# Products of the identity at the ends and begins of TensorE's programs in a transformer chain on eight cores

## The chip, the cores and the metric

The kernel runs as one program on the eight NeuronCores of one Trainium2 chip. Each core computes its own rows of the result from its own copy of the inputs, and no core waits for another inside the kernel. The metric is the device time of the slowest core in microseconds (us). TensorE's clock has two levels, 2.4 GHz (1.00 in the profile's PEclk) and 1.2 GHz (0.50).

## The reference

`x` is 4 x 1024 tokens of 320 features, `ctx_768` is 4 x 64 context tokens of 192 features. Four layers follow each other (shortened):

```
x = L0(x, ctx)   # three softmax attentions to 16 context tokens each, 8 heads of 40, gated sum, W_out, + x
x = L1(x, ctx)   # x += attn(LN(x), LN(x));  x += attn(LN(x), ctx);  x += geglu(LN(x)); 20 heads of 16
                 #   with q, k, v and the attention weights rounded to 8 bits (steps from global maxima)
x = L2(x, ctx)   # the same three steps without rounding: self-attention, cross-attention, feed-forward
x = L3(x, ctx)   # x += attn(x, ctx)
def attn(x, ctx):
    q, k, v = heads(x @ Wq), heads(ctx @ Wk), heads(ctx @ Wv)
    return merge(softmax(q @ k.T * scale) @ v) @ Wo + bo
def geglu(x): a, g = split(x @ W1 + b1);  return a * gelu(g) @ W2 + b2
```

All arithmetic is fp32 except where values are rounded or split into bf16 parts.

## The kernel before

Because the rounding steps of L1 are maxima over the whole batch, every core computes L0, L1's self-attention and the score side of L1's cross-attention for all 32 tiles of 128 tokens. From there on it works on its own 8 tiles (`TB`), and behind L2's self-attention on its own 4 (`NO`).

The kernel is a row of programs, one `nc.Block()` each. In a block every engine has its own list of instructions: PE (TensorE), DVE (VectorE), ACT (ScalarE), POOL (GpSimd) and SP, which issues the DMAs. Inside a list the order is that of the code, and semaphores tie the lists together. Where a block ends, all engines meet; `Stage.__exit__` (L105) adds a small block in which POOL clears the stage's semaphores. So a block's successor starts when the last engine has arrived.

The blocks, in order, with the names of their tiles in the trace:

- `layer0` (tiles `l_...`): the last block runs `scores`, `turn` and `out` for 32 tiles on PE; its last instructions on PE are `out` (L344), on DVE the sums and norm statistics of the last tiles (L447, L449).
- `prepare_norm` (L453): ACT takes the roots of the variances (L458, with a table load), DVE their reciprocals (L463). PE has no instruction in it. It stands in front of each block below whose input goes through a layer norm.
- `project_qkv` (`s1q_`): DVE normalises a tile (L735), PE transposes it (L761), ACT applies gain and shift (L805), PE projects (L781, L787).
- `row_maxima`, `shift_rows`, `attend`, `exponentials`, `rounded_values` (`s1m_`, `s1s_`, `s1a_`, `k1s_`, `k1a_`): the long middle of the kernel, up to about 1980 us.
- `feed_forward` (`f_`), for 8 tiles, and further on again for 4: DVE normalises four tiles (L1757), PE transposes them (`turn`, L1690), ACT copies them with gain and shift (L1732, three per tile), then `up` (L1700, L1703) and, last on PE, `down` (L1716).
- `project_split` (`s2q_`): four tiles transposed at once (L603), then nine jobs of projections (L614); SP stores their bf16 parts to DRAM (L567) and the block ends when these have landed.
- `attend_float` (`s2a_`): first the values of four tiles (L2632, `ps_z`, one bank, each tile waits for ACT's copy of the one before, L2684), then the half-scores for the row maxima (L2590, waits for the loads of `qs` and `ks`), which DVE reduces (L2703), then the attention itself.
- `project_out` (`s2o_`): per tile DVE divides (L1508, L1510), PE projects (L1530), DVE adds (L1541).
- `cross_attention` (`k_`), twice, with a feed-forward between: four tiles normalised (L2180) or copied (L2178), transposed (L2077), copied by ACT, projected to queries (L2085), and then a pipeline of scores, softmax and products over four tiles.

The last calls of `program` (L2727) show the order of the end of the kernel: `project_out`, `cross_attention` (called the middle one below), `feed_forward`, `cross_attention` (the last one). The second has no `prepare_norm` ahead of it, nor has `attend_float`.

## Time and profile before

| | |
|---|---|
| median of 3 runs | 2615.58 us (2612.58 to 2618.04) |
| the profiled execution | 2610.52 us |
| its span on the slowest core (5) | 2608.7 us |
| spans of the eight cores | 2592.2 to 2608.7 us |
| PE busy | 2167.0 us, 83% of the span |
| DVE busy | 1872.5 us, 72% |
| ACT busy | 1729.3 us, 66% |

The shares are means over stages with different limits. Of the clock row of the page, `PEclk 8999965555555555579999999998558998897798`, each digit is a fortieth of the span: full clock is 9, half clock 5. Half clock stands over the row maxima (slices 7 to 17) and over the exponentials of L1's cross-attention (29 and 30). The joints between programs are too short for slices of 65 us; they are read from the timeline and from stretches cut at the joints.

### The profile page before, as it was taken

To read this page: it belongs to the slowest core of one execution; us is meant where nothing else is said; L and a number is where in the kernel's file an instruction comes from. 1 tells how busy PE (TensorE), PEld (TensorE's weight loads), DVE (VectorE), ACT (ScalarE), POOL (GpSimd) and SP (SyncE) were. 2 spreads that over 40 slices of the span, in tenths; PEclk is the share of its full clock that TensorE was granted. 3 is DMA by queue.
4 is the path that set the end of the run, shared out by engine and by line. 5 is a ranking of instruction groups with operands and counts; after the bars stand their busy time and mean duration, and the time that the engine had idled before them with its cause. 6 is when DMAs were issued, how large, how long until landed. Compare 5 with 4: busy or idle time off the path is not lost. (4 is left out here: it accounts for less than half of the span.)

```text
span 2608.7 us, 26204 instructions; the slowest of 8 cores (2592.2 to 2608.7 us)
## 1 busy us (share of the span) xinstructions
PE 2167.0 (83%) x8414; PEld 786.8 (30%) x8414; DVE 1872.5 (72%) x2698; ACT 1729.3 (66%) x2622; POOL 403.4 (15%) x389
## 2 busy tenths in 40 slices
PE   6989939999999999959899899986438988986796
PEld 4657721111111111112234343334013352222343
DVE  1973329999999999967899899985873123773414
ACT  2224419999999999979989999990953102562202
POOL 0210032111111340010010100101960013011001
PEclk8999965555555555579999999998558998897798
DMA  5121021221211221122222222210233005203000
GB/s 154 51 79 38 1 51 31 49 41 29 49 28 29 52 41 26 23 54 39 38 34 34 50 38 54 34 26 20 81 92 95 0 1 100 50 13 99 16 0 10
DMA packets 61791, 113.96 MB, mean 44 GB/s; under 512 B 14492, under 2 KB 46300, under 8 KB 56636
## 3 DMA queue, kind: packets, MB, share of 16 engines
q1 hardware_dynamic: 61656, 112.31, 20.3%
q8 instruction: 67, 1.10, 0.2%
q14 instruction: 68, 0.56, 0.1%
HBM read 78.22 MB, written 26.12 MB: 40 GB/s over the span
## 5 line engine op out<-in xcount | busy, mean ns | idle before, releaser
L973 PE MATMUL s1m_ps_rows<-s1m_mks,s1m_mqs 48*128 48x512 bf16 x1280 | 659.0, 617 | 103.5 <-DMA s1m_mks<-ints 39.5
L984 DVE TENSOR_REDUCE s1r_ntops<-s1m_ps_rows 128x1 f32<-128x1024 f32 x640 | 724.1, 1212 | 23.2 <-PE s1m_ps_rows L973 23.2
L990 ACT ACTIVATE s1m_ps_rows<-s1m_ps_rows,s1r_ntops 128x1024 f32<-128x1024 f32 x640 | 698.3, 1091 | 28.8 <-DVE s1r_ntops L984 28.8
L1363 ACT ACTIVATE s1a_w<-s1a_ps_keys 128x1024 f32<-128x1024 f32 x640 | 594.7, 1101 | 26.6 <-PE s1a_ps_keys L1261 21.6
L1378 DVE TENSOR_SCALAR s1a_wq<-s1a_w 128x1024 bf16<-128x1024 f32 x640 | 436.1, 708 | 71.2 <-ACT s1a_w L1363 68.1
L1261 PE MATMUL s1a_ps_keys<-s_arena 128*128 128x512 bf16 x1280 | 373.9, 386 | 26.0 <-ACT s1a_w L1363 16.2
L973 PEld LDWEIGHTS s1m_ps_rows<-s1m_mks,s1m_mqs 48*128 48x128 bf16 x1280 | 83.0, 108 | 679.0 <-ACT s1m_ps_rows L990 617.2
L1275 PE MATMUL s1a_ps_z<-s1a_wq,s1a_vs 128*32 128x512 bf16 x1280 | 128.1, 391 | 34.1 <-DVE s1a_zs L1384 21.3
L1261 PEld LDWEIGHTS s1a_ps_keys<-s_arena 128*128 128x128 bf16 x1280 | 91.8, 98 | 182.2 <-ACT s1a_w L1363 99.9
L2703 DVE TENSOR_REDUCE s2a_halves<-s2a_ps_m 128x1 f32<-128x512 f32 x160 | 102.1, 686 | 47.7 <-PE s2a_ps_m L2590 46.9
L990 ACT ACTIVATION_READ_ACCUMULATOR s1m_ps_rows<-s1m_ps_rows,s1r_ntops 128x1 f32 x640 | 124.3, 194 | 0.0
L1768 DVE SCALAR_TENSOR_TENSOR f_inner<-f_ps_a,w_b,f_act_g 128x512 f32<-128x512 f32 x30 | 22.5, 751 | 130.7 <-ACT f_act_g L1741 130.7
L2670 ACT ACTIVATE s2a_w<-s2a_ps_s 128x1024 f32<-128x1024 f32 x80 | 78.7, 1025 | 42.8 <-PE s2a_ps_s L2609 42.7
L1741 ACT ACTIVATE f_act_g<-f_ps_g,w_b 128x512 f32<-128x512 f32 x30 | 20.7, 690 | 121.2 <-PE f_ps_a L1703 121.2
L805 ACT ACTIVATE s1q_xT<-s1q_ps_t,s1x_shift,s1x_gain 128x128 f32<-128x128 f32 x96 | 37.1, 458 | 88.3 <-PE s1q_ps_t L761 88.3
L2323 PE MATMUL k1s_ps_s<-s_arena,k1s_q_int 128*128 128x512 bf16 (+1 forms) x96 | 43.4, 544 | 61.8 <-ACT k1s_q_int L2335 61.8
L916 POOL TENSOR_SCALAR s_arena<-s_arena,s_inv 128x1024 f32<-128x1024 f32 x19 | 21.1, 1113 | 428.1 <-DMA ints<-s1m_stage 418.5
L360 ACT ACTIVATE s_arena<-s_arena 128x384 f32<-128x384 f32 x32 | 16.8, 525 | 105.9 <-DVE s_arena L395 105.9
L1275 PEld LDWEIGHTS s1a_ps_z<-s1a_wq,s1a_vs 128*32 128x32 bf16 x1280 | 33.2, 92 | 173.8 <-issue 79.9
L781 PE MATMUL s1q_ps<-s1q_xT,s1x_wqk 128*128 128x256 f32 x320 | 79.2, 395 | 3.1 <-ACT s1q_xT L805 1.7
L2590 PE MATMUL s2a_ps_m<-s2a_ks,s2a_qs 96*128 96x512 bf16 x160 | 62.9, 424 | 15.3 <-DVE s2a_halves L2703 11.5
L735 DVE TENSOR_SCALAR s1q_xn<-s1x_X,meanvar,rstd 128x320 f32<-128x320 f32 x64 | 21.3, 377 | 75.1 <-PE s1q_ps_t L761 74.8
(300 smaller groups left out, 2899.5 us busy)
## 6 DMA issues: line engine op xcount, KB each, us to landing
s_arena<-ints SPq DMA_DIRECT2D x120, 128.0 KB, 10.5
ints<-s1m_stage SPq DMA_DIRECT2D x12, 768.0 KB, 6.9
s1m_mqs<-ints SPq DMA_DIRECT2D x60, 128.0 KB, 3.8
s1m_mks<-ints SPq DMA_DIRECT2D x60, 128.0 KB, 5.6
s1x_X<-in_x_dram SPq DMA_DIRECT2D x4, 1280.0 KB, 12.3
x<-s1x_X SPq DMA_DIRECT2D x4, 1280.0 KB, 10.2
s_arena<-s1a_zs SPq DMA_DIRECT2D x80, 64.0 KB, 2.3
exps<-k1s_e SPq DMA_DIRECT2D x8, 640.0 KB, 3.0
```

What stands on the lines that cost most here:

```text
L781: nc.tensor.matmul(out, left(slice(0, P), c), right(slice(0, P), c), start=c == 0, stop=False)
L973: last = nc.tensor.matmul(ps[:, m % 4, c * 512:(c + 1) * 512], qs[n % 2][:, h, t * P:(t + 1) * P], ks[n % 2][:, h, c * 512:(c + 1) * 512], ...
L984: dve.tensor_reduce(ntops[:, m:m + 1], ps[:, m % 4, :], AX_X, ALU.max, negate=True).then_inc(topped, 1)
L990: act.activation(ps[:, m % 4, :], ps[:, m % 4, :], ACT.Exp, bias=ntops[:, m:m + 1], accum_out=sums[:, m:m + 1]).then_inc(exped, 1)
L1261: last = nc.tensor.matmul(ps_s[:, m % SB, a * 512:(a + 1) * 512], ks[n % 2][:, h, kt * P:(kt + 1) * P], qs[n % 2][:, h, qh * 512:(qh + 1) ...
L1275: last = nc.tensor.matmul(ps_z[32 * h:32 * h + 32, :], vs[:, n % 2, h, kt, :], wq[:, (2 * step + h // 2) % 6, (h % 2) * 512:(h % 2 + 1) * ...
L1363: act.activation(w[:, n % 4, :], ps_s[:, n % SB, :], ACT.Exp).then_inc(exped, 1)
L1378: dve.tensor_scalar(wq[:, n % 6, :], w[:, n % 4, :], MAGIC, MAGIC, ALU.add, ALU.subtract).then_inc(rounded, 1)
L2323: last = nc.tensor.matmul(ps_s[:, n % 2, c * 512:c * 512 + nh * CK], q_int[0:kc, n % 2, c, :], kblk[0:kc, c, n // TB, 0:nh, :].rearrange(" ...
L2590: nc.tensor.matmul(ps_m[:, m % 2, :], qs[g % NB][0:nr, h, t * P:(t + 1) * P], ks[g % NB][0:nr, h, half * 512:(half + 1) * 512], start=True ...
L2670: act.activation(w[:, 2 * (kt % 2) + p, :], ps_s[:, p, :], ACT.Exp, scale=float(DH) ** -0.5).then_inc(exped, 1)
L2703: dve.tensor_reduce(halves[:, g % 2].rearrange("p n a -> p (n a)")[:, m:m + 1], ps_m[:, m % 2, :], AX_X, ALU.max).then_inc(h_topped, 1)
```

## The change

A function `keep_warm(nc, bank, count)` issues `count` products of the 128 x 128 bf16 identity with itself into a PSUM bank. No engine reads them, and each overwrites the one before. It is called in PE's list only:

| program | at its begin | at its end |
|---|---|---|
| `layer0` | | 64 |
| `project_qkv` | 16 | |
| `feed_forward` (twice) | 32 | 64 |
| `project_split` | 16 | 96 |
| `attend_float` | | 96, behind a wait for the last half maximum |
| `project_out` | | 32, behind a wait for three of the four additions |
| `cross_attention` (twice) | 16 | 48, the first time only |

Nothing else is changed, on any engine.

```diff
+def keep_warm(nc, bank, count):
+    for _ in range(count):
+        nc.tensor.matmul(bank[:, 0:P], nc.identb[:], nc.identb[:], start=True, stop=True)
...
@@ layer0, PE, behind the last out(n - 4)
+            keep_warm(nc, ps_t, 64)
@@ project_split, PE
+            keep_warm(nc, ps[:, 0, :], 16)
             pe.wait_ge(loaded, total)
             turn(0)
             for job in range(NJ):
                 product(job)
                 if job == 1:
                     turn(1)
+            keep_warm(nc, ps_x[:, 0, :], 96)
@@ project_qkv, PE
+            keep_warm(nc, ps[:, 0, :], 16)
             pe.wait_ge(weights.loaded, weights.total)
@@ project_out, PE, behind the last product
+            pe.wait_ge(added, NO - 1)
+            keep_warm(nc, ps_o[:, 0, :], 32)
@@ feed_forward, PE
+            keep_warm(nc, ps_o[:, 0, :], 32)
             pe.wait_ge(loaded, total)
             sweep(pe, turn, up, down)
+            keep_warm(nc, ps_g[:, 0, :], 64)
@@ cross_attention, PE
+            keep_warm(nc, ps_q, 16)
             pe.wait_ge(loaded, total)
...
             pipeline(NO, [(wo, 4), (e_turn, 2), (pv, 3), (scores, 0), (e_turn_rest, 2)])
+            if out is None:
+                keep_warm(nc, ps_q, 48)
@@ attend_float, PE, behind the last product
+            pe.wait_ge(h_topped, NM * NG)
+            keep_warm(nc, ps_m[:, 0, :], 96)
```

PE's instructions where layer 0 ends and the QKV projection begins; `ident` and `identb` are the identity in fp32 and bf16, `s1q_xn` the normalised tiles, and the lines of the changed kernel lie up to some 20 further down. Before:

```order
L344 MATMUL l_ps_o<-s_arena 128x320 x6
L287 UNCONDITIONAL_BRANCH
L753 UNCONDITIONAL_BRANCH
L761 MATMUL s1q_ps_t<-ident,s1q_xn 128x128 x6
L781 MATMUL s1q_ps<-s1q_xT,s1x_wqk 128x256 x8
```

and now:

```order
L351 MATMUL l_ps_o<-s_arena 128x320 x6
L133 MATMUL l_ps_t<-identb 128x128 x64
L294 UNCONDITIONAL_BRANCH
L763 UNCONDITIONAL_BRANCH
L133 MATMUL s1q_ps<-identb 128x128 x16
L771 MATMUL s1q_ps_t<-ident,s1q_xn 128x128 x6
L791 MATMUL s1q_ps<-s1q_xT,s1x_wqk 128x256 x8
```

Nothing has moved; 64 products stand ahead of the branch that leaves layer 0 and 16 ahead of the first transposes.

PE's instructions where the projections of the second self-attention (`s2q_`) end and its values (`s2a_ps_z`) begin. Before:

```order
L614 MATMUL s2q_ps_w<-s_xT,w_w 128x512 x6
L614 MATMUL s2q_ps_w<-s_xT,w_w 64x512 x3
L561 UNCONDITIONAL_BRANCH
L2581 UNCONDITIONAL_BRANCH
L2632 MATMUL s2a_ps_z<-w_wv,s_xT 128x320 x12
L2590 MATMUL s2a_ps_m<-s2a_ks,s2a_qs 128x512 x2
```

and now:

```order
L622 MATMUL s2q_ps_w<-s_xT,w_w 128x512 x6
L622 MATMUL s2q_ps_w<-s_xT,w_w 64x512 x3
L133 MATMUL s2q_ps_x<-identb 128x128 x96
L569 UNCONDITIONAL_BRANCH
L2599 UNCONDITIONAL_BRANCH
L2650 MATMUL s2a_ps_z<-w_wv,s_xT 128x320 x12
L2608 MATMUL s2a_ps_m<-s2a_ks,s2a_qs 128x512 x2
```

Here only the end of the earlier program has got products; the later one begins as before.

## Rows read from the trace of the kernel before

**Rows 1.** cores: us from first to last instruction, mean granted clock:

```profile
core 5: 2608.7 us, clock 0.780
core 6: 2606.7 us, clock 0.783
```

**Rows 2.** timeline: start us, us, engine, operation, tiles, count [idle before <- releaser]:

```profile
177.82 0.18 DVE L449 BATCH_NORM_AGGREGATE meanvar<-stats 128x2 f32<-128x6 f32 x1
...
183.18 1.25 DVE L735 TENSOR_SCALAR s1q_xn<-s1x_X,meanvar,rstd 128x320 f32<-128x320 f32 x4 [0.31 <-PEq L455]
...
183.99 1.51 PE L761 MATMUL s1q_ps_t<-ident,s1q_xn 128*128 128x128 f32 x6 [8.20 <-DVE s1q_xn L735]
```

**Rows 3.** stretches: length, busy us (count) of PE, PEld, DVE, ACT, POOL, clock, DMA share, GB/s:

```profile
180.40:187.00 6.60, 1.51 (x6) 1.13 (x6) 2.91 (x9) 3.64 (x8) 0.00 (x0) 0.50 0.46 154
1989.90:1995.90 6.00, 6.00 (x7) 2.51 (x8) 0.00 (x0) 1.23 (x1) 0.00 (x0) 0.50 0.02 7
2136.20:2142.80 6.60, 2.79 (x12) 2.24 (x12) 2.33 (x7) 2.14 (x3) 0.00 (x0) 0.50 0.01 2
2144.40:2150.40 6.00, 5.99 (x13) 2.00 (x13) 0.69 (x1) 0.60 (x1) 0.00 (x0) 1.00 0.00 0
2172.40:2176.90 4.50, 0.00 (x0) 0.00 (x0) 0.68 (x1) 1.71 (x3) 2.25 (x2) 1.00 0.49 175
2177.20:2179.80 2.60, 0.00 (x0) 0.00 (x0) 0.00 (x0) 0.00 (x0) 0.00 (x0) 0.50 0.28 65
2179.90:2196.80 16.90, 15.29 (x24) 6.71 (x24) 0.00 (x0) 1.31 (x3) 15.08 (x6) 0.50 0.92 137
2548.60:2552.40 3.80, 3.80 (x5) 1.26 (x5) 0.00 (x0) 0.89 (x2) 2.07 (x3) 0.50 0.00 0
```

**Rows 4.** timeline of core 5: values and half-scores begin:

```profile
2179.92 3.84 PE L2632 MATMUL s2a_ps_z<-w_wv,s_xT 128*128 128x320 f32 x6 [7.60 <-PEq L107]
...
2196.87 1.03 PE L2590 MATMUL s2a_ps_m<-s2a_ks,s2a_qs 96*128 96x512 bf16 x2
```

**Rows 5.** timeline of core 6, PE alone: the same two places:

```profile
2181.77 3.81 PE L2632 MATMUL s2a_ps_z<-w_wv,s_xT 128*128 128x320 f32 x6 [7.58 <-PEq L107]
...
2193.65 0.60 PE L2590 MATMUL s2a_ps_m<-s2a_ks,s2a_qs 96*128 96x512 bf16 x2 [0.26 <-DMA s2a_ks<-k_parts]
```

**Rows 6.** timeline, PE alone: ten bf16 transposes at either clock:

```profile
1948.85 1.25 PE L2399 MATMUL k1a_ps_p<-identb,k1a_wq 128*128 128x128 bf16 x10
...
1959.24 0.73 PE L2399 MATMUL k1a_ps_p<-identb,k1a_wq 128*128 128x128 bf16 x10
```

**Rows 7.** timeline: first feed-forward ends, self-attention 2 begins:

```profile
2133.96 0.18 DVE L449 BATCH_NORM_AGGREGATE meanvar<-stats 128x2 f32<-128x6 f32 x1
...
2138.76 1.52 DVE L577 TENSOR_SCALAR s2q_xn<-own_x,meanvar,rstd 128x320 f32<-128x320 f32 x4 [0.31 <-PEq L455]
...
2139.35 2.79 PE L603 MATMUL s2q_ps_x<-ident,s2q_xn 128*128 128x128 f32 x12 [8.14 <-DVE s2q_xn L577]
```

**Rows 8.** timeline: output projection ends, middle cross-attention begins:

```profile
2368.89 15.25 PE L1530 MATMUL s2o_ps_out<-s_wo,s_zT 128*128 128x320 f32 x24 [10.57 <-DVE s_zT L1510]
...
2385.70 0.18 DVE L449 BATCH_NORM_AGGREGATE meanvar<-stats 128x2 f32<-128x6 f32 x1
...
2389.89 3.42 DVE L2180 TENSOR_SCALAR k_xn<-own_x,meanvar,rstd 128x320 f32<-128x320 f32 x4 [0.31 <-PEq L455]
```

**Rows 9.** timeline: middle cross-attention ends, second feed-forward begins:

```profile
2455.23 0.18 DVE L449 BATCH_NORM_AGGREGATE meanvar<-stats 128x2 f32<-128x6 f32 x1
...
2460.75 1.51 PE L1690 MATMUL f_ps_t<-ident,f_xn 128*128 128x128 f32 x6 [7.08 <-DVE f_xn L1757]
```

**Rows 10.** timeline: first feed-forward begins:

```profile
1983.58 1.25 DVE L1757 TENSOR_SCALAR f_xn<-own_x,meanvar,rstd 128x320 f32<-128x320 f32 x4 [0.57 <-PEq L1679]
...
1984.39 1.51 PE L1690 MATMUL f_ps_t<-ident,f_xn 128*128 128x128 f32 x6 [6.68 <-DVE f_xn L1757]
```

**Rows 11.** timeline: last cross-attention begins:

```profile
2544.64 3.19 PE L2077 MATMUL k_ps_s<-ident,k_xn 128*128 128x128 f32 x12 [5.94 <-DVE k_xn L2178]
```

## The prediction

> **What bounds the kernel now.** I read the cores first, then the granted clock of TensorE (PE) at each joint between programs, then the instructions in order of time on both sides of each joint. The eight cores don't wait for each other, so the time is that of the slowest: core 5 at 2608.7 us, with core 6 only 2.0 us behind [rows 1]. The profiled execution took 2610.52 us, 1.8 us more than its span, and the median of the three runs shown is 2615.58 us. I make the sum in microseconds of core 5's span and add it to that median.
>
> The change touches none of the long stages. It adds work only where one program ends and another begins, so what has to be read there is who ends last, how long PE stands, and at which clock it comes back. After the first program (layer 0) PE ends at 175.79 (183.99 less 8.20 of idle), VectorE (DVE) at 178.00, and the next program's first transposes come at 183.99 [rows 2]. The clock is half from 180.4 on, at most 4.6 us after PE's last work; at the joint into the second self-attention it is full until 2176.9 and half from 2177.2, 4.6 to 4.9 us after PE ended at 2172.32 [rows 3, 4]. Between most of these programs stands a small one that takes the roots for the layer norm; PE has nothing in it, and its length is counted from the moment when the last engine has arrived.
>
> What half clock costs differs by joint. Most stages begin with a few us of PE at half clock: 6.0 us at the start of the first feed-forward, 3.8 us of the projections of the last cross-attention [rows 3]. The large one is the stage of values on core 5: at half clock the whole way, 16.9 us [rows 3], half-scores from 2196.87, 17.0 us after it began at 2179.92 [rows 4]. On core 6 the same work takes 11.9 us (2181.77 to 2193.65), and there its end waits for a transfer [rows 5]. So 5.1 us lie there, and whether a core gets them is already decided by chance now.
>
> **Price of one product.** The nearest rows are bf16 transposes of the same shape: ten in 1.25 us at half clock, the last of them some 0.31, so 0.104 us from start to start; ten in 0.73 at full clock, the last 0.22, so 0.057 us [rows 6]. 16, 32, 48, 64 and 96 products are then 0.9, 1.8, 2.7, 3.65 and 5.5 us at full clock, and 16 and 32 are 1.66 and 3.33 us at half clock.
>
> **Products at ends.** They run in order behind PE's last real product, and a program is over when the last engine has arrived. Layer 0: 175.79 + 3.65 = 179.45 against DVE's 178.00, so everything behind comes 1.45 us later. First feed-forward: PE ends at 2131.21 (2139.35 less 8.14), + 3.65 = 2134.86 against DVE's 2134.14: +0.7 [rows 7]; the second repeats the pattern: +0.7. Output projection of self-attention 2: PE ends at 2384.14 (2368.89 + 15.25) at half clock, + 3.33 = 2387.5 against 2385.88: +1.6; its added wait (three additions done) is met before the last product ends and costs nothing [rows 8]. Middle cross-attention: 2453.67 (2460.75 less 7.08) + 2.7 = 2456.4 against 2455.41: +1.0 [rows 9]; where a core is at half clock there, more. Behind the projections of self-attention 2 (96): 2172.32 + 5.5 = 2177.8; transfers run in the stretch from 2177.2 to 2179.8 while every engine stands [rows 3] and the next program starts at 2179.92, so this is covered. Behind its attention (96): PE stands 10.57 us before 2368.89, so 5.5 us are covered too [rows 8], and its added wait is for maxima long done. Ends: 5.45 us. Below, the cost would be nothing if an engine reported the end before its products were through; above, 2.5 us more if the clock is half at the middle cross-attention's end.
>
> **Products at begins.** They stand in front of PE's first transposes, which before waited only for DVE's first tile. First QKV projection: DVE starts at 183.18, transposes at 183.99; 16 products at half clock end at about 184.85: +0.85 [rows 2]. Self-attention 2: DVE at 2138.76, transposes 2139.35; 16 end at 2140.4: +1.05 [rows 7]. First feed-forward: PE is in the program by 1983.5 (DVE waited for it until 1983.58), transposes at 1984.39; 32 end at 1986.9: +2.5 [rows 10], and no step behind has room for it, since ScalarE's copies wait for these transposes and the first products for the copies. The second repeats it: +2.5, or 1.0 on a core whose clock has not fallen yet; I take 2.1. Middle cross-attention: four tiles take DVE 3.42 us from 2389.89, PE's 16 end at 2391.5, so only the first tile is late and the last is not: 0 [rows 8]; the last one likewise. Begins: 6.5 us. Costs together: 12.0 us.
>
> **What comes back.** It hangs on the idle that is left. With a norm program in between, the new idle is at least what that program takes: layer 0 to QKV 5.2 us (178.00 to 183.18), feed-forward to self-attention 2 4.6, into the middle cross-attention 4.0 (2385.88 to 2389.89), into the second feed-forward about 4.4 (2455.41 to 0.9 us ahead of 2460.75) [rows 2, 7 to 9]. These are as long as the idles after which the clock fell, or nearly, so I give them nothing for the ends. In two joints there is no norm program. Into the values: 2177.8 to 2179.92, 2.1 us. Into the last cross-attention: the transposes at 2544.64 stand 5.94 us behind PE's end at 2538.70 [rows 11]; products until 2542.35 and again from the program's begin leave 1.7 us. There I expect the clock to hold on most cores, not on all. Values: 5.1 us on a core like core 5, none on one like core 6; weight 0.65, 3.3 us. Last cross-attention: half of the 3.8 us of projections at half clock, 1.9, and 0.3 on the transposes; weight 0.75, 1.7 us. At the middle cross-attention 16 products and 12 transposes at half clock keep PE busy for almost all of the 4.5 us before its projections, so on some cores the clock will have risen by then: 1.9 by 0.45, 0.9 us. In the feed-forwards a clock that rises early falls again while PE waits for ScalarE's twelve copies, so nothing. The sum is 12.0 - 3.3 - 1.7 - 0.9 = +6.1 us: 2615.6 + 6.1 = **2621.7 us**, 0.23% slower. Core 6 speaks for it: it has no gain in the values and pays the rest, and would become the slowest.
>
> The transposes alone can raise the clock by the trace: on core 5 it was half until 2142.8 and full at 2144.4, with 12 fp32 transposes in between [rows 3, 7]. The Trainium skill, "TensorE: Matmul & The Clock Gate", Part 4, says that full clock doesn't engage for transposes, which don't count as busy in the same way. By it the middle cross-attention's 0.9 us would be gone and the forecast 2622.6; by the trace it stays.
>
> **Rivals.**
> (a) Faster: the clock holds through the norm programs as well. It decides between 4.0 and 4.9 us of idle: at one joint the clock was full for 4.6 us after the last work, which speaks for it, and at both it was half soon after, which speaks against [rows 3]. Then products cost full-clock prices (ends 3.95, begins 0.1 + 0.25 + 0.9 + 0.9, together 6.1) and the half-clock begins go: first feed-forward 3.0, values 5.1, output projection about 5 of its 15.25, and 1.9 each for QKV, the second feed-forward and both cross-attentions, if all begin like the last one: 20.7 in all. 2615.6 - 14.6 = 2601.
> (b) No difference: the costs stand, but both short joints and the middle cross-attention gain in full on every core, 9.2 us: +2.8, 2618.4; or the ends cost nothing because PE reports before its products are through (the change then hardly does what it says at ends): 2616.3.
> (c) Slower, with nothing back: the clock falls in the 2.1 and 1.7 us too. Against it: both are less than half of what was seen. +12.0: 2627.6.
> (d) Slower, with a dearer product. The rows show only ten in a row [rows 6]; if a long row spaces them by 0.081 us, 240 products at four full-clock ends cost 5.8 us more, the 96 before the values end at 2180.1 and hold their program up by about 1 us, but the clock surely holds there (-1.8): +11, 2627. The Trainium skill gives such a spacing in "TensorE: Matmul & The Clock Gate", section "Back-to-back issue gap": about 81 ns for a sustained stream of weight loads and products of 128 columns.
>
> **How the numbers follow.** Forecast 0.34, (a) 0.20, (b) 0.32, (c) 0.09, (d) 0.05. Slower by over 0.2% (5.2 us, about what a measurement of this kernel can tell from no change) is the forecast with (c) and (d), 0.48; within it (b), 0.32; faster (a), 0.20. The range goes from 2604, which takes in half of (a), to 2629 above (c) and (d).
>
> **What would show it.** In the changed kernel's profile: the next program after layer 0 about 1.4 us later behind PE's last product; transposes of the feed-forwards 3.3 us behind PE's entry; the granted clock at 1.00 in the first tile of values and in the last cross-attention's projections, and at 0.50 when QKV, both feed-forwards and the output projection begin. Full clock at these four would make me wrong towards (a); 0.50 in the values on most cores towards (c). If DVE still is the last to arrive at the ends, my 5.45 us were nothing.

## The result, and the profile after

| | before | after |
|---|---|---|
| median of 4 runs | 2615.66 us | 2630.43 us |
| ratio of the compared runs | | 1.0051 (95%: 1.0031 to 1.0070) |
| profiled execution | 2610.52 us | 2630.51 us |
| spans of the eight cores | 2592.2 to 2608.7 us | 2604.7 to 2628.7 us |
| mean of the eight spans | 2603.8 us | 2615.9 us |

The change makes the kernel 0.5% slower, some 13 us: slower, as forecast, but by about twice the forecast 6.1 us. The median lies 1.4 us above the range, the mean of the three compared runs (2628.7 us) at its upper edge. Executions in which the cores of one die (four of the eight) ran at a lower clock are left out of every comparison below, and the profile of one experiment (`begins_only`) is such an execution, so only its four other cores are used.

The cores of the changed kernel, as in [rows 1]:

```profile
core 3: 2604.7 us, clock 0.791
core 4: 2627.1 us, clock 0.782
core 5: 2628.7 us, clock 0.781
```

Between these two profiles the mean core got 12.1 us longer and the slowest 20.0. Over all compared runs the slowest got some 13 us longer; the 20.0 comes from a short execution before (2610.52) beside the longest one after (2630.51). Core 6, which the prediction made the slowest, has 2609.5 us and is among the short ones.

**The prices.** The timeline of core 5 where layer 0 ends and the QKV projection begins, which answers to [rows 2]:

```profile
178.41 3.74 PE L133 MATMUL l_ps_t<-identb 128*128 128x128 bf16 x64
...
180.61 0.18 DVE L457 BATCH_NORM_AGGREGATE meanvar<-stats 128x2 f32<-128x6 f32 x1
...
187.30 1.86 PE L133 MATMUL s1q_ps<-identb 128*128 128x128 bf16 x16 [5.15 <-PEq L463]
187.31 1.25 DVE L745 TENSOR_SCALAR s1q_xn<-s1x_X,meanvar,rstd 128x320 f32<-128x320 f32 x4 [0.31 <-PEq L463]
...
188.96 1.48 PE L771 MATMUL s1q_ps_t<-ident,s1q_xn 128*128 128x128 f32 x6
```

The 64 products take 3.74 us, 0.058 us each, and end at 182.15, 1.36 us behind DVE (180.79), and the small norm program starts that much later. Then DVE's first tile to PE's first transposes takes 1.65 us instead of 0.81. The begin of the first feed-forward, for [rows 10]; the ends of the output projection and of the middle cross-attention, for [rows 8, 9]:

```profile
1989.99 1.25 DVE L1772 TENSOR_SCALAR f_xn<-own_x,meanvar,rstd 128x320 f32<-128x320 f32 x4 [0.57 <-PEq L1692]
1990.17 3.57 PE L133 MATMUL f_ps_o<-identb 128*128 128x128 bf16 x32 [6.05 <-PEq L463]
...
1993.54 1.49 PE L1703 MATMUL f_ps_t<-ident,f_xn 128*128 128x128 f32 x6
...
2390.01 3.60 PE L133 MATMUL s2o_ps_out<-identb 128*128 128x128 bf16 x32
...
2391.64 0.18 DVE L457 BATCH_NORM_AGGREGATE meanvar<-stats 128x2 f32<-128x6 f32 x1
...
2461.76 4.93 PE L133 MATMUL k_ps_q<-identb 128*128 128x128 bf16 x48
...
2463.38 0.18 DVE L457 BATCH_NORM_AGGREGATE meanvar<-stats 128x2 f32<-128x6 f32 x1
```

From DVE's first tile to the transposes it is 3.55 us instead of 0.81. The output projection ends 1.8 us behind DVE; the middle cross-attention 3.1 us, since this core is at half clock there.

**The values.** PE on core 5 and on core 4 where the 96 products meet the values, for [rows 4]:

```profile
2185.64 5.53 PE L133 MATMUL s2q_ps_x<-identb 128*128 128x128 bf16 x96
2193.32 2.05 PE L2650 MATMUL s2a_ps_z<-w_wv,s_xT 128*128 128x320 f32 x6 [2.14 <-PEq L107]
```

```profile
2180.55 5.53 PE L133 MATMUL s2q_ps_x<-identb 128*128 128x128 bf16 x96
2188.23 3.83 PE L2650 MATMUL s2a_ps_z<-w_wv,s_xT 128*128 128x320 f32 x6 [2.14 <-PEq L107]
```

The products are covered and the idle that is left is 2.14 us, as forecast; one core came through it at full clock and one didn't. Core 5 in stretches, columns as in [rows 3]:

```profile
2001.00:2140.00 139.00, 139.00 (x438) 67.38 (x438) 23.74 (x45) 17.93 (x32) 6.77 (x8) 1.00 0.00 0
2148.50:2162.40 13.90, 11.64 (x24) 5.01 (x22) 2.21 (x5) 2.70 (x4) 0.00 (x0) 0.50 0.00 1
...
2193.30:2204.50 11.20, 8.28 (x24) 3.87 (x24) 0.00 (x0) 1.75 (x4) 11.03 (x4) 1.00 0.95 141
2374.80:2390.00 15.20, 15.17 (x24) 6.69 (x24) 6.00 (x13) 0.00 (x0) 0.00 (x0) 0.50 0.22 63
2562.00:2575.40 13.40, 11.39 (x24) 3.55 (x24) 1.94 (x2) 3.96 (x6) 2.60 (x4) 1.00 0.00 0
...
2602.70:2628.70 26.00, 17.65 (x70) 9.09 (x70) 5.51 (x8) 2.76 (x9) 0.00 (x0) 0.50 0.06 20
```

The values (2193.3) and the queries of the last cross-attention (2562.0) are at full clock, as hoped. But transposes and projections of self-attention 2 are at half clock for 13.9 us, where before, on this core, full clock came at most 5.0 us behind the first transposes [rows 3, 7]; and the kernel's last 26 us are at half clock. The first of these two holds for most cores: full clock came 13.8 to 14.1 us behind these transposes on six of eight, where before it came first after 3.0 to 3.5 us on five and after 8.6 to 9.4 on three. From the first projection to the values that makes 39.7 to 39.9 us instead of 35.5 to 38.8.

The mean of the eight cores, stretch by stretch, from the first instructions of the stages in all timelines:

| stretch | forecast | measured |
|---|---|---|
| start to QKV projection | +2.3 | +3.3 |
| QKV projection to first feed-forward's products | +2.5 | +1.8 |
| to projections of self-attention 2 | +1.75 | +0.2 |
| these projections, to the values | 0 | +2.1 |
| values, to the half-scores | -3.3 | -1.2 |
| half-scores, to the output projection | 0 | -0.2 |
| to the queries of the middle cross-attention | +0.7 | +0.6 |
| to the second feed-forward's products | +3.1 | +3.5 |
| to the last cross-attention | +0.7 | 0.0 |
| last cross-attention | -1.7 | +2.0 |
| sum | +6.1 | +12.1 |

Each row compares one profile with one profile, and stretches that no edit touches differ between profiles too: from the kernel before, layer 0 by up to 1.0 us in the mean of the cores, the values by up to 2.0. Measured at the joint itself the first row is as forecast: from DVE's last norm statistics of layer 0 to the first QKV transposes it is 5.98 us before and 8.18 after, +2.2 on every core. The rest of the +3.3 lies inside layer 0, whose work is unchanged. The same measure gives +1.7 at the begin of self-attention 2 (forecast 1.75) and +4.4 at the begin of the second feed-forward (forecast 3.1): three cores came to the end of the middle cross-attention at half clock.

### The profile page after: what moved, and what is told of

It is laid out like the page before. It is cut to its first block and busy times, and to the rows that moved or that the text cites. A ratio compares the mean times of both kernels' runs of the same rounds, so it can differ in the third digit from the quotient of the medians.

```text
span 2628.7 us, 27388 instructions; the slowest of 8 cores (2604.7 to 2628.7 us)
## 1 busy us (share of the span) xinstructions
PE 2213.5 (84%) x9006; PEld 830.5 (32%) x9006; DVE 1873.0 (71%) x2698; ACT 1727.9 (66%) x2622; POOL 405.3 (15%) x389
## 5 line engine op out<-in xcount | busy, mean ns | idle before, releaser
L984 PE MATMUL s1m_ps_rows<-s1m_mks,s1m_mqs 48*128 48x512 bf16 x1280 | 658.9, 617 | 103.7 <-DMA s1m_mks<-ints 39.7
L1272 PE MATMUL s1a_ps_keys<-s_arena 128*128 128x512 bf16 x1280 | 376.9, 389 | 24.6 <-ACT s1a_w L1374 15.1
L2341 PE MATMUL k1s_ps_s<-s_arena,k1s_q_int 128*128 128x512 bf16 (+1 forms) x96 | 43.4, 545 | 61.6 <-ACT k1s_q_int L2353 61.6
## 6 DMA issues: line engine op xcount, KB each, us to landing
s_arena<-ints SPq DMA_DIRECT2D x120, 128.0 KB, 10.2
s1x_X<-in_x_dram SPq DMA_DIRECT2D x4, 1280.0 KB, 13.8
```

Of the source, the lines that this page charges most:

```text
L984: last = nc.tensor.matmul(ps[:, m % 4, c * 512:(c + 1) * 512], qs[n % 2][:, h, t * P:(t + 1) * P], ks[n % 2][:, h, c * 512:(c + 1) * 512], ...
L1272: last = nc.tensor.matmul(ps_s[:, m % SB, a * 512:(a + 1) * 512], ks[n % 2][:, h, kt * P:(kt + 1) * P], qs[n % 2][:, h, qh * 512:(qh + 1) ...
L2341: last = nc.tensor.matmul(ps_s[:, n % 2, c * 512:c * 512 + nh * CK], q_int[0:kc, n % 2, c, :], kblk[0:kc, c, n // TB, 0:nh, :].rearrange(" ...
```

## The experiments

Two theories to begin with. A: the sum of the prediction, each product costs what it delays and gives back half clock behind it. B: what counts is at which moment PE's clock falls and rises in the sparse stages (those in which PE often waits), and the products move that moment. Each kernel was timed in five rounds beside the kernel before. "Mean core" is the mean of the eight spans over the compared runs, against that of the kernel before in the same rounds (2603.0 to 2605.4 us).

| kernel | ratio (95%) | mean core |
|---|---|---|
| `ends_only` | 1.0039 (1.0024 to 1.0054) | +10.5 us |
| `begins_only` | 1.0044 (1.0030 to 1.0057) | +10.8 |
| `front_only` | 1.0034 (1.0013 to 1.0056) | +8.6 |
| `short_joints` | 1.0004 (0.9977 to 1.0030) | +2.6 |
| `k3_begin` | 1.0003 (0.9993 to 1.0014) | +1.1 |
| `rest_without_k3` | 1.0075 (1.0055 to 1.0096) | +15.1 |
| `ff_begins` | 1.0037 (1.0023 to 1.0051) | +8.6 |
| `fill_pipeline` | 1.0008 (0.9996 to 1.0019) | 0.0 |
| `k3_later` | 1.0014 (0.9987 to 1.0041) | +3.1 |
| `one_hole` | 0.9976 (0.9955 to 0.9997) | -4.2 |
| `values_and_out` | 0.9961 (0.9935 to 0.9987) | -5.1 |
| `fills_together` | 0.9963 (0.9950 to 0.9975) | -9.3 |

### The change in parts

`ends_only`: the changed kernel without the six calls at begins.

```diff
-            keep_warm(nc, ps[:, 0, :], 16)
-            keep_warm(nc, ps[:, 0, :], 16)
-            keep_warm(nc, ps_o[:, 0, :], 32)
-            keep_warm(nc, ps_q, 16)
```

> The 464 products at the seven ends stay, those at the begins are gone. Theory A, the sum of the prediction: ends cost 5.45 us, the values give back 3.3 and the last cross-attention some 1.5 (its idle is 2.3 us instead of 1.7): +0.7 us, a ratio of 1.000 to 1.001. Theory B, that a large part of the changed kernel's time is the clock's phase inside the two cross-attentions (in its profile the stretch from the middle cross-attention's queries to the second feed-forward is 3.8 us longer in the mean of the eight cores, and the last pipeline 2.2 us, 6.6 on four of them), and that these follow from PE coming into them already busy: the last pipeline is again 66.7 us on some cores, and the time is +5 us or more, ratio 1.002 or above.

`begins_only`: only those four lines (six calls), nothing at ends.

> The products at the six begins stay, those at the ends are gone. Theory A: 0.85 (QKV) + 1.05 (self-attention 2) + 2.5 and 2.1 (feed-forwards) = 6.5 us of cost, 0.9 back at the middle cross-attention: +5.6 us, ratio 1.002. In the changed kernel's profile the clock was up at the first transposes of the first feed-forward on four cores, so that the begin there cost 1.5 to 2 us and not 2.5: then +4.5. Theory B: the queries of both cross-attentions begin at full clock on some cores, and where they do the pipeline behind them is 5 us longer: +8 us or more, ratio 1.003.

`front_only`: both, but nothing from the output projection of self-attention 2 on.

```diff
-            pe.wait_ge(added, NO - 1)
-            keep_warm(nc, ps_o[:, 0, :], 32)
-            keep_warm(nc, ps_o[:, 0, :], 32)
+            keep_warm(nc, ps_o[:, 0, :], 32 if tiles == TB else 0)
-            keep_warm(nc, ps_g[:, 0, :], 64)
+            keep_warm(nc, ps_g[:, 0, :], 64 if tiles == TB else 0)
-            keep_warm(nc, ps_q, 16)
-            if out is None:
-                keep_warm(nc, ps_q, 48)
```

> Everything ahead of the output projection of self-attention 2 as in the changed kernel; the products from there on (32, 16, 48, 32, 64, 16) are gone. Theory A: costs 1.45 + 0.85 + 0.7 + 1.05 + 2.5, gain 3.3 in the values: +3.2 us, ratio 1.001, and what is missing to the changed kernel, some 10 us of 13 to 15, is the rear part. Theory B says the same of the sum, but places it: from the queries of the middle cross-attention to the second feed-forward some 64 to 65 us in the mean of the cores as before, and the last pipeline 60 us on seven of eight. If instead the time stays at +10 us or more, the rear part is innocent and the cost lies ahead of it.

`short_joints`: against the kernel before, only the two joints without a norm program.

```diff
+            keep_warm(nc, ps_x[:, 0, :], 96)
+            keep_warm(nc, ps_g[:, 0, :], 0 if tiles == TB else 64)
+            keep_warm(nc, ps_q, 0 if out is None else 16)
```

> Only the two joints that have no norm program between them keep their products: 96 at the end of the projections of self-attention 2, 64 at the end of the second feed-forward and 16 at the begin of the last cross-attention. Theory A: cost 0.7, gain 3.3 in the values and 1.7 in the last cross-attention: -4.3 us, ratio 0.998. Theory B: in the values -3.3 as well, but the last cross-attention, whose queries then begin at full clock, has its pipeline at 66.7 instead of 60.1 us on about half the cores, which takes up to 6.6 us on the slowest: between 0 and +4 us, ratio 1.000 to 1.001.

A falls. The two halves cost 10.5 and 10.8 us and the whole no more than 12, so the parts don't add; `ends_only` had 5.45 us of cost in the sum and `begins_only` 6.5. The long last pipeline came as B expected in `ends_only` (64.2 to 66.7 us on six cores), on two cores of `short_joints` (64.2 and 66.7), and in `begins_only`, where the queries began at full clock on three of the four cores used (65.1 to 65.2 us; the fourth 64.2). `begins_only` had cost 5.6 us by A and 8 or more by B. `front_only` was to cost 3.2 by both, and it cost 8.6: both missed. Its profile, of its shortest execution, has +2.2 us in the projections of self-attention 2, +1.1 in the middle cross-attention and nothing in the last one, so B placed the loss too far behind.

`short_joints` shows what the 96 products do. Core 0, two stretches from the first product of the values (2175.7) on:

```profile
2175.70:2176.10 0.40, 0.40 (x2) 0.32 (x3) 0.00 (x0) 0.00 (x0) 0.40 (x1) 0.93 0.00 0
2176.10:2192.20 16.10, 14.52 (x24) 6.05 (x22) 0.00 (x0) 1.31 (x3) 14.62 (x6) 0.50 0.90 129
```

The clock is still up when the values begin and falls 0.4 us later, with PE busy, and on this core it stays down to their end. On all eight cores it fell 0.1 to 0.7 us behind the begin; on three it was up again 3.5 to 7.4 us in. So 2.1 us of idle can cost the clock. The half-scores came 15.0 us behind the values in the mean, as in the profile before (14.9). But that profile was a good one: over the six profiles with the old code here the mean is 15.9 us (14.9 to 16.9), and over the five with the 96 products 14.6, with the clock up through the values on 11 of 40 cores. The products are worth some 1.3 us here, not 3.3.

### The last cross-attention

`k3_begin`: one edit in the whole kernel.

```diff
+            keep_warm(nc, ps_q, 0 if out is None else 16)
```

> One edit in the whole kernel: 16 products at the begin of the last cross-attention, while DVE still makes the first tile. Theory A (a product costs what it delays and gives back what half clock cost behind it): the transposes come 0 to 0.3 us later, the clock may rise earlier: 0 to -2 us, ratio 0.999 to 1.000. Theory B (what decides is at which point of the sparse pipeline the clock falls): PE is busy 1.3 us earlier, so on a part of the cores the clock rises 3.4 us earlier, before or with the queries, and falls earlier too, at about 13 us instead of 17.5 us behind their begin; then the pipeline from the queries to the end takes 64 to 66.7 us instead of 60.1: +2 to +5 us, ratio 1.001 to 1.002.

The queries began at full clock on four cores; there the stretch from them to the end took 65.0 to 65.1 us, on the other four 60.1 to 60.3. That is what B expects. From the first transposes to the queries it was 0.6 us shorter, and the mean core lost only 1.1 us, the slowest nothing that can be told.

`rest_without_k3`: the changed kernel without its 64 and 16 products there.

```diff
-            keep_warm(nc, ps_g[:, 0, :], 64)
+            keep_warm(nc, ps_g[:, 0, :], 64 if tiles == TB else 0)
-            keep_warm(nc, ps_q, 16)
+            keep_warm(nc, ps_q, 16 if out is None else 0)
```

> The changed kernel less the 64 products at the end of the second feed-forward and the 16 at the begin of the last cross-attention. Theory A: 0.7 us of cost and 1.7 us of gain go: +1 us against the changed kernel. Theory B: the last pipeline is back at 60.1 us on at least six cores (the changed kernel has 66.3 to 66.8 on four), so it is 3 us below the changed kernel in the mean of the cores, and up to 6 on the slowest: a ratio to before of about 1.003 instead of 1.005.

Both theories missed: B had expected 1.003, and it came out no faster than the changed kernel (the intervals overlap). Three cores had 68.5 to 68.6 us in the last stretch. On these the clock had risen 4.8 us behind the begin of the queries, later than on the others (3.7 to 4.6).

`ff_begins`: only the products at the begin of both feed-forwards.

```diff
+            keep_warm(nc, ps_o[:, 0, :], 32)
```

> Only the 32 products at the begin of each feed-forward. The prediction has 2.5 + 2.1 = 4.6 us for them and nothing back: ratio 1.0018. The ledger of the changed kernel has about 1.3 us from the begin to the first products of the first feed-forward, since the clock is up already at the transposes on four cores: then 2.5 to 3 us for both, ratio 1.001. If a late-falling clock is the cost, the joint behind the first feed-forward shows it: projections of self-attention 2 at half clock for 8 us behind their first product and 39.8 us to the values instead of 35.5: +6 us or more.

The first feed-forward gave most of its cost back: from DVE's first tile to the transposes it was 2.6 us longer, from there to the first products 0.4 shorter and in the rest 1.8 shorter, since the clock is up from the transposes on, on seven of eight cores. What the kernel did cost lay behind: +2.7 us up to the second feed-forward's transposes, which is its own 32 products, and +2.2 in the last stretch (66.7 us on four cores). The values were 1.3 us longer, no more than they differ between profiles without any edit there.

`k3_later`: no product at all; DVE makes one more copy.

```diff
                 if weights.gain is None:
+                    if n == 0:
+                        dve.tensor_copy(e[:, 1, 0:D], nc.X[:, n, :])
                     dve.tensor_copy(xn[:, n, :], nc.X[:, n, :]).then_inc(normed, 1)
```

> No product anywhere. In the last cross-attention DVE makes one more copy of a 128x320 tile, which nothing reads, ahead of its first tile, so that everything behind it comes 0.5 to 0.9 us later (four such copies take 3.42 us). Theory A, each edit costs its own time: +0.5 to +0.9 us, ratio 1.000. Theory B, what decides is at which point of the pipeline the clock falls: before, PE rises to full clock 3.9 to 4.6 us behind the begin of the queries and the pipeline takes 60.1 to 60.4 us on seven cores; in the kernels with products a rise at 3.1 to 3.5 us went with 64.2 or 66.7 us. The copy moves the rise to 3.1 to 3.9, so the same lengths come on at least three cores with no product: +2 to +5 us in the mean of the cores' last stretch. If it stays at 60 on seven cores, the length follows from the products and not from the moment.

Spans, and PE's rows of the queries, of cores 3 and 6:

```profile
core 3: 2595.7 us, clock 0.785
...
core 6: 2611.7 us, clock 0.777
```

```profile
2535.41 4.84 PE L2092 MATMUL k_ps_q<-k_xT,x_wq 128*128 128x512 f32 x6 [0.75 <-ACT k_xT L2152]
```

```profile
2544.83 2.08 PE L2092 MATMUL k_ps_q<-k_xT,x_wq 128*128 128x512 f32 x2 [0.75 <-ACT k_xT L2152]
```

60.3 us to the end on core 3 and 66.9 on core 6, with the same instructions and the same extra copy. The end of core 3's pipeline, then core 6's, in stretches, columns as in [rows 3]:

```profile
2563.20:2593.80 30.60, 19.23 (x144) 10.69 (x144) 17.37 (x19) 7.46 (x17) 0.00 (x0) 1.00 0.06 22
```

```profile
2572.50:2589.20 16.70, 11.10 (x80) 6.23 (x80) 14.22 (x14) 5.51 (x11) 0.00 (x0) 1.00 0.03 11
2589.30:2611.70 22.40, 14.71 (x65) 7.64 (x64) 3.09 (x6) 1.94 (x6) 0.00 (x0) 0.50 0.06 22
```

On core 6 the clock falls at 2589.3, 44.5 us behind the queries' begin; on core 3 it doesn't until the last 2 us. Four cores had the long form (64.4 to 66.9 us) with no product in the kernel: the moment does it, not the products. Late in this pipeline PE stands once for 2.2 us while it waits for ScalarE; this is called the late hole below. All profiles but that of `begins_only` of kernels that have no product in it fall into one pattern (88 cores in eleven profiles). On every core the clock also falls for a while 13 to 22 us behind the queries; the third column is the fall in or shortly behind the late hole, which lies some 40 to 42 us behind them:

| full clock comes, behind the queries' begin | cores | falls late, behind the queries' begin, at | queries to end |
|---|---|---|---|
| before it | 9 | 40.3 to 42.6 us | 61.2 to 66.8 us |
| 3.1 to 3.6 us | 17 | 44.1 to 44.5 | 64.2 to 66.9 |
| 3.7 to 4.5 us | 54 | not before 58 us | 60.0 to 60.4 |
| 4.6 to 4.8 us | 6 | 42.2 to 42.4 | 68.5 to 68.6 |
| 4.6 us | 2 | not before 58 us | 60.4 to 60.5 |

### Products where PE waits inside a stage

`fill_pipeline`: products ahead of the scores of tiles 2 to 4 in both cross-attentions.

```diff
                 if n:
+                    keep_warm(nc, ps_q, 40 if n == 1 else 14)
                     pe.wait_ge(centred, n)
```

> No product at an end or a begin. Instead 40, 14 and 14 products inside each of the two cross-attention pipelines, in front of the scores of the second, third and fourth tile, where PE waits 3.1, 0.95 and 0.97 us for DVE (at full clock they take 2.3, 0.8 and 0.8 us). Theory B: the fall of the clock 17.5 us behind the queries goes, and with it half clock for 10 us: the last pipeline 57 to 58 instead of 60.1 us, and no core at 64 to 68; the middle one 59 to 61 instead of 61 to 68: -5 us, ratio 0.998. Theory A says the same of the sign and 1 to 2 us less. Where the clock is at half in front of the scores, 14 products take 1.5 us and delay them by 0.5: if that is the rule, +2 us.

Both theories had expected 3 to 5 us of gain, and there is none. The stretch at half clock 17 to 28 us behind the queries shrank from 10.2 to 3.4 us, and the pipeline still took 60.1 to 60.4 us on six cores: half clock costs nothing there. DVE is busy for 8.6 of these 10.2 us before the change (core 5), so it probably sets the pace. The late fall stayed on two cores (68.5 us). It was the wrong hole.

`one_hole`: only the late hole, ahead of the late fall.

```diff
             def e_turn_rest(n, k, j):
+                if n == NO - 2:
+                    keep_warm(nc, ps_q, 30)
                 e_turn_rounds(n, j, (2,))
```

> Only 30 products in each cross-attention, in one place: in the pipeline ahead of the last two transposes of the third tile, where PE stands 2.2 to 2.5 us while ScalarE takes the fourth tile's exponentials (at full clock they take 1.7 us). Behind this hole the clock fell in every pipeline that took 64 us or more, and stayed up in those of 60. Theory B: the last pipeline takes 60.1 to 60.4 us on all eight cores and the middle one about 61.3 on all instead of 61.2 to 67.8: -3 us in the mean, more on the slowest core, ratio 0.998 to 0.999. If the lengths of 65 to 68 stay, the hole isn't the place. Theory A expects no more than 1 us either way.

PE in the hole, core 6 of `k3_later` and core 2 of this kernel, and that core's stretch behind it:

```profile
2583.75 0.85 PE L1955 MATMUL k_ps_z<-k_eT,k_vblk 128*32 128x128 f32 x20
2586.81 0.44 PE L2120 MATMUL k_ps_p<-ident,k_e 128*128 128x128 f32 x2 [2.21 <-ACT k_eT L2173]
```

```profile
2582.53 1.85 PE L133 MATMUL k_ps_q<-identb 128*128 128x128 bf16 x30
2584.81 0.44 PE L2120 MATMUL k_ps_p<-ident,k_e 128*128 128x128 f32 x2 [0.44 <-ACT k_eT L2175]
```

```profile
2570.90:2601.00 30.10, 20.85 (x174) 12.24 (x172) 17.01 (x19) 7.46 (x17) 0.00 (x0) 1.00 0.07 22
```

All eight cores now take 60.3 to 60.5 us in the last stretch and 60.9 to 61.6 from the middle cross-attention's queries to the second feed-forward (61.2 to 67.8 before the change). The middle one is the sharper test, since in the last stretch seven cores took 60.1 to 60.4 us before as well. Core 4 had full clock 3.1 us behind the middle queries in both kernels; these are its stretches from 44.1 us behind them, the same 66 products of PE, before and in `one_hole`:

```profile
2436.20:2454.50 18.30, 15.09 (x66) 7.64 (x64) 5.50 (x14) 1.94 (x6) 0.00 (x0) 0.50 0.00 0
```

```profile
2443.50:2457.00 13.50, 8.23 (x66) 4.46 (x64) 5.60 (x14) 1.94 (x6) 0.00 (x0) 1.00 0.00 1
```

Four cores had full clock 3.1 to 3.6 us behind the middle queries in each kernel: before they took 65.3 to 67.8 us to the second feed-forward, now 60.9 to 61.1. This is what B said, and the kernel is 0.24% faster.

`values_and_out`: products in PE's waits between the first values, and at the begin of the output projection.

```diff
                 if c == 0 and t:
+                    if t < VALUES_FIRST:
+                        keep_warm(nc, ps_m[:, 1, :], 5)
                     pe.wait_ge(v_copied, t)
@@ project_out, PE
+            keep_warm(nc, ps_o[:, 1, :], 12)
             for n in range(NO):
```

> Only 5 products in each wait of PE between the first four tiles of values of self-attention 2 (0.94 us each at half clock, 0.63 at full) and 12 at the begin of the output projection, in the 1.3 us in which PE waits for DVE's first tile. Both stretches show half clock although PE is busy nearly all the time: values 16.9 us on five cores and 11.5 to 11.9 on three, output projection and its joint 22.4 or 17.4 to 19.2. If the short waits keep the clock down, the values take 12 us on all cores (-3.1 us in the mean) and the output projection some 18 (-2): ratio 0.998. If the clock isn't moved by so few, the times stay and nothing is lost: 1.000.

Core 0, PE in both places:

```profile
2181.69 3.83 PE L2642 MATMUL s2a_ps_z<-w_wv,s_xT 128*128 128x320 f32 x6 [7.59 <-PEq L107]
2185.46 0.45 PE L133 MATMUL s2a_ps_m<-identb 128*128 128x128 bf16 x5
2186.05 2.08 PE L2642 MATMUL s2a_ps_z<-w_wv,s_xT 128*128 128x320 f32 x6
...
2362.85 1.44 PE L133 MATMUL s2o_ps_out<-identb 128*128 128x128 bf16 x12 [9.34 <-PEq L107]
2364.17 7.14 PE L1538 MATMUL s2o_ps_out<-s_wo,s_zT 128*128 128x320 f32 x18
```

The values start at half clock, as they did before; full clock comes 3.5 to 3.7 us in on three cores and 6.7 to 7.3 on five. Half-scores come 11.5 to 13.0 us behind them on all eight cores; in the six other profiles that have nothing there but the old code, 39 of 48 cores took 16.9 us or more. The output projection with its joint takes 16.7 to 17.2 us on seven cores and 21.7 on one (before, 17.4 to 22.4). The middle cross-attention became 2.9 us longer, by its late fall.

`fills_together`: the last two together.

> The edits of the two kernels that came out faster, together: 5 products in each wait between the first four tiles of values, 12 at the begin of the output projection, and 30 in the one hole of each cross-attention pipeline; nothing at any end. Alone they gave ratios of 0.9961 and 0.9976, in the mean of the cores 5.1 and 4.2 us. If they add up: -9 us, ratio 0.994. They could give more: with the first edit alone the middle cross-attention took 66.7 to 69.8 us up to the second feed-forward, where the clock fell 40 to 46 us behind the queries on all cores; where that fall lies in the filled hole (40 to 42.5 us, three cores) the length should go to 62, where it lies at 46 it stays: -11 us. If the gains overlap instead, 0.996.

The mean core gains 9.3 us, just the sum of the two. The slowest gains no more than with `values_and_out` alone, 0.37%, where 0.6% had been forecast. From the output projection on the eight cores are now alike: 16.9 to 17.2 us for it and its joint, 63.6 to 63.9 us from the middle queries to the second feed-forward, 60.1 to 60.2 in the last stretch. What still spreads the spans over 16 us lies ahead, in the long middle, and wasn't tried. This kernel is faster than the kernel before and than the changed one.

## Why the prediction was right in its sign and wrong in its size

- **Who ends last at each joint, and what the products cost there**: right on core 5, where they cost what the sum said, but for the next point: layer 0 1.36 us (forecast 1.45), QKV begin 0.84 (0.85), self-attention 2 begin 1.07 (1.05), output projection 1.8 (1.6), first feed-forward begin 2.74 (2.5). The 96 products were covered, in both places.
- **Middle cross-attention**: its end was 1.0 us by full clock; on core 5 it was 3.1, at half clock, within the 2.5 us more that the sum had put aside. At its begin "1.9 by 0.45" fits: the clock was up at the queries on five of eight cores, before on one. That transposes alone can raise the clock holds beyond core 5: before the change it rose 3.0 to 3.5 us behind the first transposes of self-attention 2 on five cores, and its first projection comes after 5.1 us.
- **"In the feed-forwards ... nothing"**: wrong in the kernel's favour. In `ff_begins` the first got back 2.2 us of 2.6 us of cost.
- **Values, "5.1 us ..., weight 0.65"**: this step failed. The idle of 2.1 us was forecast to the tenth, but "less than half of what was seen" was no reason for the clock to hold. In the changed kernel the half-scores came within 10.6 to 11.3 us on four cores and after 16.1 to 17.0 on four: -1.2 us in the mean. In `short_joints` it fell on eight of eight, and over all five kernels with these products it held on 11 of 40. And the projections ahead of the values lost 2.1 us to half clock, a term that the sum didn't have: the products around the joint in front moved the moment of full clock there from at most 9.4 to 13.8 us or more on six cores.
- **Last cross-attention, "1.9 and 0.3, weight 0.75"**: the queries began at full clock on five cores, as forecast, but the sign of what followed was wrong. The sum priced only the first 3.8 us. The stretch from queries to end became 61.2 to 66.8 us on those five, +2.2 us in the mean and 6.6 on the slowest core.
- **One core for all**: the sum was made for core 5 and the time is that of the slowest of eight. The stages whose length hangs on the moment of a fall differ from core to core, so core 5's rows could not give it. Over the compared runs, though, the slowest core (+13 us) moved little more than the mean core (+12.1 in the profiles), so this is the smaller part of the miss.
- **Rivals**: (a) falls: QKV, self-attention 2 and the middle cross-attention began their transposes at half clock on all eight cores. (b) falls in both forms: the short joints gained 1.2 us and lost 2.0 in the mean instead of gaining in full, and DVE had arrived 1.4 to 3.1 us before the products at three ends were through, so they did cost. (c), nothing back, has the size of the result, 2627.6, though for another reason: something came back in the feed-forward and the values, and more was lost elsewhere. A third of the loss (4.1 of 12.1 us) lies in two stages that the sum had at nothing or at a gain. (d) falls: 64 products took 3.74 us and 96 took 5.53, 0.058 us each. The Trainium skill, "TensorE: Matmul & The Clock Gate", section "Back-to-back issue gap", has about 81 ns for such a stream; these rows decide for 58.

Shown by experiment: the late fall and its price (`k3_later`, `one_hole`), the values' fall behind 2.1 us of idle (`short_joints`), the feed-forward's gain (`ff_begins`). Argued only: which share of the 12.1 us each stage has, since the parts don't add; that the products moved the moment in the projections of self-attention 2, which is read from the profiles and was not tried by itself. Why the late fall comes behind a hole of 2.2 us on some cores and not on others, with equal instructions, is open beyond the table above.

## What to carry to other kernels

Products that keep the clock up belong into waits of PE that are inside a stage and in front of its PE-bound stretch, where they are covered; at the end of a program they mostly only put off the fall, and if PE is the last to arrive they cost their own time. Before adding any, find in the trace of several cores the hole behind which the clock falls and what the work behind it costs at half clock: half clock in a stretch that another engine paces costs nothing. And where a stage's length has two or three values over the cores, price a change by how it moves the cores between them, on the slowest, not by one core's rows.

## What the runs showed of the hardware

- One more copy on DVE, which brought the queries 0.8 us later, made the pipeline 64.4 to 66.9 us on four cores and left 60.3 on four. On the four long ones full clock came 3.4 to 3.5 us behind the queries' begin and fell again 44 us behind it, on the others it came after 3.8 us and stayed.
- A fall can come after the idle, when PE is busy again: 0.1 to 1.0 us into the values, behind 2.1 us of idle. Over five kernels with this idle the clock was down there on 29 of 40 cores.
- PE was busy for 15.17 of 15.20 us with fp32 products of 128x320 at half clock, and the clock didn't rise (changed kernel, core 5, output projection). That is not so on every core: in the kernel before the clock rose 3.7 to 7.4 us into these 24 products on four cores and not at all on four. With 12 bf16 products of 128x128 directly in front it rose 2.2 to 3.2 us behind the first fp32 product on seven of eight cores, and the 24 took 9.6 us from first to last on core 0, where core 5 had 15.25 before [rows 8].
- 5 bf16 products in each of three waits of 0.5 us were enough that no core of 16 kept half clock through the values, where 39 of 48 had done so.
